# A macaron block on one core: order of the first loads, and of the first steps on VectorE

## The chip, the cores and the metric

The kernel runs on one core of one Trainium2 chip. The metric is the device time of one execution in microseconds (us), and a kernel's figure is the median of several executions. The kernel before takes 212.85 us.

## The reference

The input x has 8 sequences of 512 tokens with 128 features. Three layers follow each other, each with a residual:

```
x = x + 0.5 * ffn(layernorm(x), rhs)
x = x + attention(layernorm(x), Wq, bq, Wk, bk, Wv, bv, Wo, bo, nrope_freq)
x = x + 0.5 * ffn(layernorm(x), rhs)
```

`ffn` is an int8 product: each row of the input is divided by its largest magnitude over 127 and rounded, `rhs` likewise by column; the integer product is multiplied by both scales ("dequantised"). `attention` has two heads of 64 features, and the upper 32 features of q and k of each head are rotated by position-dependent angles that come from `nrope_freq`. A softmax over all 512 keys, the product with v and an output projection with bias follow.

## The kernel before, in words

The kernel is written engine by engine, with semaphores between the engines. Every sequence goes through five stages, and in step s the stages work on different sequences: A is the first ffn (sequence s + 3), L the statistics of the attention's layer norm (s + 2), B the projections, rotation and operand transposes (s + 1), C scores and softmax (s), D the output projection (s - 1), E the second ffn (s - 2). Steps 1 to 7 are written once in `step`, but the start (steps -3 to 0) is written out by hand, in one fixed order for each engine. An engine runs its instructions strictly in the order written, and a wait holds up all that stands behind it there.

Only this start is touched by the change. What it does on each engine, in order:

**SyncE** issues all loads on one queue (L277 to L289): sequence 0 of x (256 KB), the frequency (broadcast to 128 partitions), `rhs`, Wq, Wk, Wv, the bias rows bq and bk (each broadcast to 128 partitions), Wo, bv as a column, the bias row bo (broadcast), and sequence 1 of x. Then it waits for each sequence before it issues the next one (L288). Wq, Wk, Wv, the biases and Wo all count on the semaphore `ld_w3`, and whoever waits for it waits for all eight of them. Both sequence 0 and the later sequences count on `x_loaded`.

**GpSimd** (POOL) makes the identity and other constants, then the first reciprocal standard deviation with a power (L376). Next it waits for all of `ld_w3` and writes `bv_mat` (L447), makes the rotary frequencies with another power, `inv_freq` (L450), and runs `rstd_a(-2)` (sequence 1, for the ffn) and `rstd_l(-2)` (sequence 0, for the attention), each one power on 128x4. Last come `trig`, `cos2` and `sin2` (L455 to L461), which need ScalarE's sines.

**VectorE** (DVE) makes sequence 0's statistics (`stats_a(-3)`), the quantised weight, centres and quantises sequence 0, and finishes the weight scales (`ffn_weight_back`, up to L690). Then come, in this order, `stats_a(-2)` (statistics of sequence 1: L724, L729, L732), `dequantise_a(-3)` (four instructions of L839), `add_a` (the residual, L345), `stats_l(-2)` (the statistics of the result), `rotary_angles` (L662 to L664), `output_constant` (L695, which needs bo's row and a product of TensorE), and `first_rows_l(-2)`, which writes `a_xn` (L739) and needs `rstd_l`. `quantise(-2)` (sequence 1, L794 to L809) follows, and later the bias of q (L783).

**ScalarE** (ACT) copies transposes out of PSUM, makes the sines (L608), and centres sequence 1 (`rows_a(-2)`, L513). **TensorE** (PE) multiplies sequence 0's first ffn (L1101), makes the output constant (L949, needs `bv_mat` and Wo), runs 14 filler products (`keep_clock(14)`, L1045, each recorded as two), and then waits for `a_xn`, transposes it (L1053) and projects q (L1015), transposes sequence 1's quantised rows (L1092), projects k, multiplies sequence 1's ffn (L1101), projects v, and runs 8 more fillers before it transposes the operands of the scores (L1027, needs ScalarE's `q_hi`).

Of the kernel before, what the change touches and what calls it, by code (L numbers as in the profile page):

```python
# [25 lines left out]
def macaron_block(nc, x_d, wq_d, bq_d, wk_d, bk_d, wv_d, bv_d, wo_d, bo_d, freq_d, rhs_d, out_d):  # L26
# [15 lines left out]
    NB, T, E = x_d.shape  # L42
    P = 128
# [8 lines left out]
    x_v = x_d.rearrange("b (p t) e -> b p (t e)", p=P)  # L52
# [3 lines left out]
    with ctx:  # L56
        def sb(name, shape, dt=F32):
            return ctx.enter_context(nc.sbuf_tensor(name, shape, dt))
# [4 lines left out]
        def sem(name):  # L63
            return ctx.enter_context(nc.semaphore(name))
# [8 lines left out]
        b_qk = sb("b_qk", [P, 2, E])  # L73
        bv_col = sb("bv_col", [P, 1])
        bv_mat = sb("bv_mat", [P, P])
        bo_row = sb("bo_row", [P, E])
# [73 lines left out]


        ld_w = sem("ld_w"); ld_w2 = sem("ld_w2"); ld_w3 = sem("ld_w3")
        x_loaded = sem("x_loaded")
        k_pool = sem("k_pool")
        k_dve = sem("k_dve")
        k_act = sem("k_act")
# [46 lines left out]
        FIRST, LAST = -3, NB + 1  # L203
# [5 lines left out]
        def runs(stage, s):  # L209

            if not isinstance(s, int):
                return True
            return 0 <= s + OFFSET[stage] < NB

        def steps(eng, step):


            for s in range(1, LOOP[0]):
                step(s)
            with eng.Fori(*LOOP) as s:  # L220
                step(s)
            for s in range(LOOP[1], LAST):
                step(s)


        def cnt(stage, s, n=1):
            done = s + OFFSET[stage] + 1
            if isinstance(s, int):
                done = min(max(done, 0), NB)
            return done * n  # L230

        def prev(stage, s, n=1):
            return cnt(stage, s - 1, n)


        def rounds(s):
            return s - FIRST + 1

        def after(eng, *users):

            for ran, which, value in users:
                if ran:
                    if not isinstance(value, int) or value > 0:
                        eng.wait_ge(which, value)
                    return

        def apart(eng):


            eng.wait_ge(k_pool, 2)  # L250
# [5 lines left out]
        def half(tiles, j):  # L256

            return tiles[:, j * NT // 2:(j + 1) * NT // 2]
# [12 lines left out]
        def seq(b):  # L271
            return X[:, bass.ds(b * NT, NT), :]


        @block.sync
        def _(sp):
            sp.dma_start(seq(0).rearrange("p t e -> p (t e)"), x_v[0]).then_inc(x_loaded, 16)  # L277
            sp.dma_start(freq[:, :], freq_d.rearrange("(a n) -> a n", a=1).broadcast_to([P, 1])).then_inc(ld_w, 16)
            sp.dma_start(rhs_sb[:, :], rhs_d).then_inc(ld_w2, 16)
            for i, w in enumerate((wq_d, wk_d, wv_d)):  # L280
                sp.dma_start(w_qkv[:, i, :], w).then_inc(ld_w3, 16)
            for i, bias in enumerate((bq_d, bk_d)):
                sp.dma_start(b_qk[:, i, :], bias.rearrange("(a n) -> a n", a=1).broadcast_to([P, E])).then_inc(ld_w3, 16)
            sp.dma_start(w_o[:, :], wo_d).then_inc(ld_w3, 16)
            sp.dma_start(bv_col[:, :], bv_d.rearrange("(n a) -> n a", a=1)).then_inc(ld_w3, 16)
            sp.dma_start(bo_row[:, :], bo_d.rearrange("(a n) -> a n", a=1).broadcast_to([P, E])).then_inc(ld_w3, 16)
            for b in range(1, NB):
                sp.wait_ge(x_loaded, 16 * b)  # L288
                sp.dma_start(seq(b).rearrange("p t e -> p (t e)"), x_v[b]).then_inc(x_loaded, 16)  # L289

            def step(s):
                if runs("B", s):
                    for h in range(H):

                        sp.wait_ge(ak_ok[h], cnt("B", s))
                        after(sp, (True, st_ps[h], cnt("C", s, NT)))
                        sp.dma_start(BK[h][0:HD, :].bitcast(F32), AK[h][0:HD, :].bitcast(F32)).then_inc(bk_ok[h], 16)
                if runs("E", s):
                    sp.wait_ge(res_ok, cnt("E", s))
                    dst = out_v[bass.ds(s - 2, 1)].rearrange("b p n -> (b p) n")  # L300
                    sp.dma_start(dst, seq(s - 2).rearrange("p t e -> p (t e)")).then_inc(stored, 16)

            step(-1)
            step(0)
            steps(sp, step)
            for j in range(2):
                sp.wait_ge(half_res_ok[j], 1)
                sp.dma_start(out_v[NB - 1][:, j * NT // 2 * E:(j + 1) * NT // 2 * E],
                             half(seq(NB - 1), j).rearrange("p t e -> p (t e)")).then_inc(stored, 16)
            sp.wait_ge(stored, 16 * (NB + 1))  # L310
# [31 lines left out]
        def add_a(eng, g, s):  # L342

            eng.wait_ge(f_y_a, cnt("A", s))
            g.tensor_tensor(seq(s + 3), f_y[:, 0:NT, :], seq(s + 3), ALU.add).then_inc(x1_ok, 1)  # L345
# [8 lines left out]
        def _(pool):  # L354
# [18 lines left out]
            def layernorm_rstd(rstd, var, n0, n1, var_ok, rstd_ok, count):  # L373

                pool.wait_ge(var_ok, count)
                g.tensor_tensor(rstd[:, n0:n1], var[:, n0:n1], half_pow[:, n0:n1], ALU.pow).then_inc(rstd_ok, 1)  # L376

            def rstd_a(s):
                after(pool, (True, f_back_ok, rounds(s) - 1))
                layernorm_rstd(f_rstd, f_var, 0, NT, fa_var_ok, fa_rstd_ok, cnt("A", s))  # L380

            def rstd_l(s):

                first = isinstance(s, int) and s == -2
                if not first:
                    pool.wait_ge(floor_ok, 2)
                    pool.wait_ge(a_var_ok, cnt("L", s))
                    g.tensor_tensor(a_negm[:, :], a_mv[:, :, 0], neg_one[:, 0:NT], ALU.mult).then_inc(a_negm_ok, 1)
                after(pool, (True, a_xn_ok, cnt("L", s) - 1))
                layernorm_rstd(a_rstd, a_var, 0, NT, a_var_ok, a_rstd_ok, cnt("L", s))  # L390
                if not first:
                    pool.wait_ge(a_negm_ok, cnt("L", s) - 1)
                    pool.wait_ge(a_rstd_ok, cnt("L", s))
                    g.tensor_tensor(a_shift[:, :], a_negm[:, :], a_rstd[:, :], ALU.mult).then_inc(a_shift_ok, 1)
# [53 lines left out]

            pool.wait_ge(k_dve, K_BASE)
            g.tensor_tensor(inv_freq[:, :], base[:, 3:4].broadcast_to([P, HALF]), expo[:, :], ALU.pow).then_inc(k_pool, 1)  # L450
            rstd_a(-2)
            rstd_l(-2)

            pool.wait_ge(k_act, 2)
            g.tensor_tensor(trig[:, 0], sines[:, 0], sines[:, 0], ALU.mult)  # L455
# [193 lines left out]
        def _(dve):  # L649
            v = nc.vector  # L650

            n = [0]

            def const(ins):
                n[0] += 1
                ins.then_inc(k_dve, 1)
                dve.wait_ge(k_dve, n[0])

            def rotary_angles():

                dve.wait_ge(k_pool, 11)
                const(v.tensor_tensor(angle[:, :, :], pos[:, :, :], inv_freq[:, :].unsqueeze(1).broadcast_to([P, NT, HALF]), ALU.mult))  # L662
                v.tensor_scalar(half_angle[:, 0], angle[:, :, :], math.pi / (T - 1), PI_BELOW, ALU.mult, ALU.min)
                const(v.tensor_scalar(half_angle[:, 1], angle[:, :, :], -math.pi / (T - 1), math.pi / 2, ALU.mult, ALU.add))  # L664
# [27 lines left out]
            def output_constant():  # L692

                dve.wait_ge(k_pe, 4)
                const(v.tensor_tensor(c_out[:, :], M0[:, 0:E], bo_row[:, :], ALU.add))  # L695
# [56 lines left out]
            def stats_a(s):  # L752

                apart(dve)
                dve.wait_ge(x_loaded, cnt("A", s, 16))
                after(dve, (True, f_xn_a, prev("A", s)))
                after(dve, (True, fa_rstd_ok, prev("A", s)))
                statistics(s + 3, f_stats, f_mv, f_var, 0, A_STATS, cnt("A", s))

            def stats_l(s):  # L760

                apart(dve)
                dve.wait_ge(x1_ok, cnt("L", s))
                after(dve, (True, a_shift_ok, prev("L", s) - 1))
                statistics(s + 2, a_stats, a_mv, a_var, 0, L_STATS, cnt("L", s))
# [77 lines left out]
            def dequantise_a(s):  # L843
                dequantise(s, 0, (f_mm_a, cnt("A", s)), M2, f_y_a)
# [4 lines left out]
            def step(s):  # L849
# [6 lines left out]
                if runs("A", s):  # L856
                    stats_a(s)
# [39 lines left out]
            centred_rows(0, 0, (fa_mv_ok, cnt("A", -3)), f_xn_a)  # L897
            quantise(-3)
            ffn_weight_back()
            stats_a(-2)  # L900
            dequantise_a(-3)
            add_a(dve, v, -3)
            stats_l(-2)
            rotary_angles()
            output_constant()
            first_rows_l(-2)
# [372 lines left out]
```

## Time and profile before

| | us |
|---|---|
| median of 3 executions | 212.85 |
| the three executions | 212.84, 212.85, 214.31 |
| the profiled execution | 214.25 |
| its span, from first to last instruction | 212.5 |
| TensorE busy | 190.2 |
| VectorE busy | 170.2 |
| ScalarE busy | 127.7 |
| GpSimd busy | 122.8 |

The span is what the profile's times count in; the device time lies 1.75 us above it. The profiled execution is 1.4 us longer than the median and close to the longest of the three. The mean granted TensorE clock over the span is 0.973 of full speed. Busy time is the union of an engine's instructions; an engine waits where a semaphore or its own queue holds it.

### The profile page before, as it was taken

The page shows a single profiled execution, that of the slowest core. Times are in us where ns is not written, and L with a number is a line of the kernel's source. Part 1 is how long each engine was busy: PE and PEld are TensorE (multiplying, and loading weights), DVE is VectorE, ACT ScalarE, POOL GpSimd, SP SyncE. Part 2 cuts the span into 40 slices and gives each one's busy share as a digit, 9 for nine tenths or more (in the row PEclk, how much of TensorE's full clock was granted, in tenths as well). Part 3 has the DMA queues.
Part 4 walks back from the last instruction along what each step waited for, and adds up shares of the span by engine and source line. Part 5 has one row for each costly group of instructions (what it writes and reads, how often), then busy time and mean ns, then how long its engine had stood idle before and what let it go on. Part 6 is the DMA issues. An engine that isn't in the chain of part 4 may idle for free.

```text
span 212.5 us, 4644 instructions
## 1 busy us (share of the span) xinstructions
PE 190.2 (90%) x1476; PEld 171.9 (81%) x1476; DVE 170.2 (80%) x499; ACT 127.7 (60%) x256; POOL 122.8 (58%) x174
## 2 busy tenths in 40 slices
PE   0284998998999999999999999999999999999862
PEld 0183986797989988898889888988898999898750
DVE  4968696998688878999899989987768765467793
ACT  2033458847757768776877687776776672565201
POOL 5277453996569538847984797487584643003141
PEclk9998599999999999999999999999999999999995
DMA  4623302000200110012001200120021003000111
GB/s 105 79 91 104 96 23 49 2 3 6 45 5 0 25 28 0 0 29 74 0 0 28 71 0 0 35 64 5 0 52 50 0 0 99 3 2 3 51 49 49
DMA packets 5185, 7.03 MB, mean 33 GB/s; under 512 B 944, under 2 KB 2224, under 8 KB 5168
## 3 DMA queue, kind: packets, MB, share of 16 engines
q1 hardware_dynamic: 5168, 6.82, 12.5%
q8 instruction: 9, 0.15, 0.3%
q14 instruction: 8, 0.07, 0.1%
HBM read 2.62 MB, written 2.10 MB: 22 GB/s over the span
## 4 chain that ended last, share of the span: by engine, by line
PE 62%; DVE 21%; issue 7%; DMA 2%; SPq 2%; ACT 2%; DVEq 1%; POOL 0%; ACTq 0%
PE ST L1008 10%; PE M L1015 10%; PE OB L1008 9%; PE SM L963 6%; PE ST L995 5%; PE ST L996 5%; DVE f_y L839 3%; PE M L1079 3%; DVE f_xs L804 3%; DMA X<-in_L_attn_x 2%; DVE q_lo L701 2%; DVE f_amax L794 2%; PE M L1133 2%; PE SM L1037 2%; DVE f_stats L724 2%
## 5 line engine op out<-in xcount | busy, mean ns | idle before, releaser
L701 DVE TENSOR_REDUCE q_lo<-SM 128x1 fp32r<-128x512 f32 x64 | 42.6, 686 | 15.4 <-PE SM L963 15.2
L490 ACT ACTIVATE PT<-ST 128x512 f32<-128x512 f32 x64 | 34.7, 594 | 13.5 <-PE ST L996 13.4
L1008 PEld LDWEIGHTS OB<-V,PT 128*128 128x128 f32 x256 | 31.2, 192 | 1.8 <-issue 0.6
L1008 PE MATMUL ST<-V,PT 128*128 128x66 f32 (+1 forms) x256 | 32.2, 275 | 0.5 <-ACT PT L490 0.5
L1008 PE MATMUL OB<-V,PT 128*128 128x66 f32 (+1 forms) x256 | 32.3, 274 | 0.0
L1008 PEld LDWEIGHTS ST<-V,PT 128*128 128x128 f32 x256 | 30.9, 191 | 0.9 <-ACT PT L490 0.6
L1015 PE MATMUL M<-w_qkv,xnT 128*128 128x128 f32 x192 | 30.2, 298 | 0.7 <-ACT xnT L535 0.7
L376 POOL TENSOR_TENSOR f_rstd<-f_var,half_pow 128x4 f32<-128x4 f32 x16 | 16.8, 1048 | 22.8 <-DVE f_var L732 22.6
L963 PE MATMUL SM<-AK,AQ 128*128 128x512 f32 x64 | 28.9, 459 | 0.5 <-DVE q_lo L701 0.3
L1015 PEld LDWEIGHTS M<-w_qkv,xnT 128*128 128x128 f32 x192 | 26.6, 207 | 1.6 <-ACT xnT L535 1.3
L995 PE MATMUL ST<-AQ,AK 128*128 128x512 f32 x64 | 27.6, 431 | 0.0
L996 PE MATMUL ST<-BQ,BK 65*128 65x512 f32 x64 | 25.4, 396 | 0.0
L513 ACT ACTIVATE f_xn<-X,f_mv 128x128 f32<-128x128 f32 (+1 forms) x56 | 18.3, 394 | 0.6 <-DVE f_mv L729 0.6
L839 DVE SCALAR_TENSOR_TENSOR f_y<-M,f_back,rhs_scale 128x128 f32<-128x128 f32 x60 | 16.6, 342 | 1.6 <-PE M L1107 1.0
L804 DVE SCALAR_TENSOR_TENSOR f_xs<-f_xn,f_inv 128x512 f32<-128x512 f32 x15 | 17.3, 1167 | 0.4
L500 ACT ACTIVATE AQ<-SM 128x512 fp32r<-128x512 f32 x16 | 9.6, 598 | 10.9 <-PE SM L1027 10.9
L724 DVE BATCH_NORM_STATS2 f_stats<-X 128x6 f32<-128x128 f32 (+1 forms) x64 | 13.9, 279 | 2.5 <-POOL bv_mat L447 1.3
L496 ACT ACTIVATE BQ<-M 65x512 fp32r<-65x512 f32 x16 | 9.5, 592 | 9.8 <-PE M L976 9.8
L410 POOL TENSOR_TENSOR f_back<-f_amax,f_rstd 128x4 f32<-128x4 f32 (+1 forms) x13 | 4.3, 331 | 18.9 <-DVE f_amax L794 15.4
L963 PEld LDWEIGHTS SM<-AK,AQ 128*128 128x128 f32 x64 | 12.0, 190 | 2.7 <-DVE q_lo L701 1.8
L322 POOL TENSOR_TENSOR rope_c<-qk,cos 128x256 f32<-128x256 f32 x15 | 10.9, 730 | 5.6 <-DVE qk L783 5.5
L996 PEld LDWEIGHTS ST<-BQ,BK 65*128 65x128 f32 x64 | 12.2, 190 | 1.5
(135 smaller groups left out, 396.5 us busy)
## 6 DMA issues: line engine op xcount, KB each, us to landing
X<-in_L_attn_x SPq DMA_DIRECT2D x8, 256.0 KB, 2.6
BK<-AK SPq DMA_DIRECT2D x16, 128.0 KB, 2.2
out<-X SPq DMA_DIRECT2D x7, 256.0 KB, 2.0
out<-X SPq DMA_DIRECT2D x2, 128.0 KB, 1.8
rhs_sb<-in_L_ffn_rhs SPq DMA_DIRECT2D x1, 64.0 KB, 2.6
w_qkv<-in_L_attn_Wq SPq DMA_DIRECT2D x1, 64.0 KB, 2.2
w_qkv<-in_L_attn_Wk SPq DMA_DIRECT2D x1, 64.0 KB, 2.2
w_qkv<-in_L_attn_Wv SPq DMA_DIRECT2D x1, 64.0 KB, 2.2
```

The lines of the kernel that those rows point to most:

```text
L376: g.tensor_tensor(rstd[:, n0:n1], var[:, n0:n1], half_pow[:, n0:n1], ALU.pow).then_inc(rstd_ok, 1)
L490: a.activation(PT[h][:, kt, :], ST[kt % 2][:, :], ACT.Exp, scale=SCALE).then_inc(exp_ok[h], 1)
L513: last = a.activation(f_xn[:, o + t:o + t + 1, 0:E], tile_of(b, t), ACT.Identity, bias=f_mv[:, o + t, 0:1], scale=-1.0)
L701: v.tensor_reduce(q_lo[:, h, qt, HD:HD + 1], SM[qt % 2][:, :], AX.X, ALU.max, negate=True).then_inc(max_ok[h], 1)
L724: last = v.bn_stats(st[:, o + t, :], tile_of(b, t))
L804: last = v.scalar_tensor_tensor(f_xs[:, o:o + NT, :], f_xn[:, o:o + NT, 0:E], -INT8_MAX, f_inv[:, o:o + NT].unsqueeze(2).broadcast_to([P, ...
L839: last = v.scalar_tensor_tensor(f_y[:, o + t, :], bank[:, t * E:(t + 1) * E], f_back[:, o + t:o + t + 1], rhs_scale[:, :], ALU.mult, ALU.mult)
L963: t_.matmul(SM[qt % 2][:, :], AQ[h][:, qt * P:(qt + 1) * P], AK[h][:, :], start=True, stop=True).then_inc(sm_ps[h], 1)
L995: t_.matmul(ST[kt % 2][:, :], AK[h][:, kt * P:(kt + 1) * P], AQ[h][:, :], start=True, stop=False)
L996: t_.matmul(ST[kt % 2][:, :], BK[h][:, kt * P:(kt + 1) * P], BQ[h][:, :], start=False, stop=True).then_inc(st_ps[h], 1)
L1008: last = t_.matmul(OB[h][:, qt * VW:(qt + 1) * VW], PT[h][:, kt, qt * P:(qt + 1) * P], V[:, bass.ds(b * NT + kt, 1), h, :].rearrange("p t ...
L1015: last = t_.matmul(bank[:, t * E:(t + 1) * E], xnT[:, t * P:(t + 1) * P], w_qkv[:, i, :], start=True, stop=True)
```

## The change

On SyncE's queue sequence 1 moves ahead of Wq, Wk and Wv; Wo and bv's column move ahead of the bias rows; and the three bias rows come last. Sequence 0 gets a semaphore of its own, `x_first`, so that two loads in flight don't share a count; the load of sequence 2 now waits for sequence 1 alone. On VectorE `stats_a(-2)` moves from ahead of `dequantise_a(-3)` to behind `stats_l(-2)`. On GpSimd the two powers change places, `rstd_l(-2)` ahead of `rstd_a(-2)`.

```
-            sp.dma_start(seq(0)..., x_v[0]).then_inc(x_loaded, 16)
+            sp.dma_start(seq(0)..., x_v[0]).then_inc(x_first, 16)
             sp.dma_start(freq[:, :], ...).then_inc(ld_w, 16)
             sp.dma_start(rhs_sb[:, :], rhs_d).then_inc(ld_w2, 16)
+            sp.dma_start(seq(1)..., x_v[1]).then_inc(x_loaded, 16)
             for i, w in enumerate((wq_d, wk_d, wv_d)):
                 sp.dma_start(w_qkv[:, i, :], w).then_inc(ld_w3, 16)
-            for i, bias in enumerate((bq_d, bk_d)):
-                sp.dma_start(b_qk[:, i, :], ...).then_inc(ld_w3, 16)
             sp.dma_start(w_o[:, :], wo_d).then_inc(ld_w3, 16)
             sp.dma_start(bv_col[:, :], ...).then_inc(ld_w3, 16)
-            sp.dma_start(bo_row[:, :], ...).then_inc(ld_w3, 16)
-            for b in range(1, NB):
-                sp.wait_ge(x_loaded, 16 * b)
+            for row, bias in ((b_qk[:, 0, :], bq_d), (b_qk[:, 1, :], bk_d), (bo_row[:, :], bo_d)):
+                sp.dma_start(row, ...).then_inc(ld_w3, 16)
+            for b in range(2, NB):
+                sp.wait_ge(x_loaded, 16 * (b - 1))
                 sp.dma_start(seq(b)..., x_v[b]).then_inc(x_loaded, 16)
...
+            rstd_l(-2)
             rstd_a(-2)
-            rstd_l(-2)
...
             def stats_a(s):
                 apart(dve)
-                dve.wait_ge(x_loaded, cnt("A", s, 16))
+                if isinstance(s, int) and s == FIRST:
+                    dve.wait_ge(x_first, 16)
+                else:
+                    dve.wait_ge(x_loaded, cnt("A", s, 16) - 16)
...
             ffn_weight_back()
-            stats_a(-2)
             dequantise_a(-3)
             add_a(dve, v, -3)
             stats_l(-2)
+            stats_a(-2)
             rotary_angles()
```

## Rows read from the trace of the kernel before

**Rows 1.** The page: busy time by engine, and shares of the chain.

```profile
PE 190.2 (90%) x1476; PEld 171.9 (81%) x1476; DVE 170.2 (80%) x499; ACT 127.7 (60%) x256; POOL 122.8 (58%) x174
PE 62%; DVE 21%; issue 7%; DMA 2%; SPq 2%; ACT 2%; DVEq 1%; POOL 0%; ACTq 0%
```

**Rows 2.** Chain of waits, 0 to 60 us: start, us, what.

```profile
10.63 1.25 issue
11.97 0.88 DVE f_stats L724 x4
...
18.18 1.37 DVE a_xn L739 x4
...
27.31 1.79 PE ST L1045 x16
```

**Rows 3.** Timeline of SyncE's queue: start, us, queue, line, operation.

```profile
2.11 0.43 SPq L281 DMA_DIRECT2D w_qkv<-in_L_attn_Wq  x1
...
5.90 0.43 SPq L289 DMA_DIRECT2D X<-in_L_attn_x  x1
...
11.81 0.35 SPq L289 DMA_DIRECT2D X<-in_L_attn_x  x1
```

**Rows 4.** The page's DMA issues: KB each, median us from issue to landing.

```profile
X<-in_L_attn_x SPq DMA_DIRECT2D x8, 256.0 KB, 2.6
...
bo_row<-in_L_attn_bo SPq DMA_DIRECT2D x1, 64.0 KB, 5.7
```

**Rows 5.** Timeline, 11 to 24 us: start, us, engine, line, operation [idle before <-releaser].

```profile
11.17 0.40 POOL L447 TENSOR_TENSOR bv_mat<-ones,bv_col 128x128 f32<-128x128 f32 x1 [2.44 <-DMA bo_row<-in_L_attn_bo]
...
11.22 0.58 PE L1101 MATMUL M<-rhs_q,f_qt 128*128 128x128 bf16 x4 [0.78 <-ACT f_qt L553]
11.53 2.90 POOL L450 TENSOR_TENSOR inv_freq<-base,expo 128x16 f32<-128x16 f32 x1
...
13.45 1.12 DVE L839 SCALAR_TENSOR_TENSOR f_y<-M,f_back,rhs_scale 128x128 f32<-128x128 f32 x4
14.39 1.01 POOL L376 TENSOR_TENSOR f_rstd<-f_var,half_pow 128x4 f32<-128x4 f32 x1
14.61 0.69 DVE L345 TENSOR_TENSOR X<-f_y,X 128x512 f32<-128x512 f32 x1
15.40 0.87 DVE L724 BATCH_NORM_STATS2 a_stats<-X 128x6 f32<-128x128 f32 x4
...
16.87 0.22 DVE L662 TENSOR_TENSOR angle<-pos,inv_freq 128x64 f32<-128x64 f32 x1
17.04 1.01 POOL L376 TENSOR_TENSOR a_rstd<-a_var,half_pow 128x4 f32<-128x4 f32 x1 [1.64 <-DVE a_var L732]
...
17.45 0.29 DVE L695 TENSOR_TENSOR c_out<-M,bo_row 128x128 f32<-128x128 f32 x1
17.67 1.26 ACT L513 ACTIVATE f_xn<-X,f_mv 128x128 f32<-128x128 f32 x4
...
18.02 0.29 POOL L455 TENSOR_TENSOR trig<-sines 128x64 f32<-128x64 f32 x1
...
20.49 0.82 POOL L461 TENSOR_SCALAR sin<-trig 128x64 f32<-128x64 f32 x1
...
23.23 0.69 DVE L783 TENSOR_TENSOR qk<-M,b_qk 128x512 f32<-128x512 f32 x1 [1.65 <-PE M L1015]
```

**Rows 6.** Stretches, TensorE alone: length, busy (instructions), granted clock, DMA share, GB/s.

```profile
17.60:19.60 2.00, 0.00 (x0) 1.00 0.37 131
...
21.10:23.40 2.30, 2.28 (x12) 0.50 0.37 86
23.40:26.70 3.30, 3.30 (x20) 0.50 0.38 129
```

**Rows 7.** Stretches, fillers of L1045 alone: PE busy, weight loads, granted clock.

```profile
12.00:16.50 4.50, 4.29 (x21) 4.50 (x22) 1.00 0.34 117
16.50:17.60 1.10, 1.07 (x9) 0.88 (x8) 1.00 0.03 7
```

**Rows 8.** The same columns for the projections of L1015, in the steady part.

```profile
118.00:124.00 6.00, 2.15 (x16) 2.02 (x16) 1.00 0.12 44
```

More of the change, by code:

```diff
@@ L152, in macaron_block @@
         ld_w = sem("ld_w"); ld_w2 = sem("ld_w2"); ld_w3 = sem("ld_w3")
-        x_loaded = sem("x_loaded")
+        x_first = sem("x_first"); x_loaded = sem("x_loaded")
         k_pool = sem("k_pool")
@@ L276, in _ @@
         def _(sp):
-            sp.dma_start(seq(0).rearrange("p t e -> p (t e)"), x_v[0]).then_inc(x_loaded, 16)
+            sp.dma_start(seq(0).rearrange("p t e -> p (t e)"), x_v[0]).then_inc(x_first, 16)
             sp.dma_start(freq[:, :], freq_d.rearrange("(a n) -> a n", a=1).broadcast_to([P, 1])).then_inc(ld_w, 16)
             sp.dma_start(rhs_sb[:, :], rhs_d).then_inc(ld_w2, 16)
+            sp.dma_start(seq(1).rearrange("p t e -> p (t e)"), x_v[1]).then_inc(x_loaded, 16)
             for i, w in enumerate((wq_d, wk_d, wv_d)):
                 sp.dma_start(w_qkv[:, i, :], w).then_inc(ld_w3, 16)
-            for i, bias in enumerate((bq_d, bk_d)):
-                sp.dma_start(b_qk[:, i, :], bias.rearrange("(a n) -> a n", a=1).broadcast_to([P, E])).then_inc(ld_w3, 16)
             sp.dma_start(w_o[:, :], wo_d).then_inc(ld_w3, 16)
             sp.dma_start(bv_col[:, :], bv_d.rearrange("(n a) -> n a", a=1)).then_inc(ld_w3, 16)
-            sp.dma_start(bo_row[:, :], bo_d.rearrange("(a n) -> a n", a=1).broadcast_to([P, E])).then_inc(ld_w3, 16)
-            for b in range(1, NB):
-                sp.wait_ge(x_loaded, 16 * b)
+            for row, bias in ((b_qk[:, 0, :], bq_d), (b_qk[:, 1, :], bk_d), (bo_row[:, :], bo_d)):
+                sp.dma_start(row, bias.rearrange("(a n) -> a n", a=1).broadcast_to([P, E])).then_inc(ld_w3, 16)
+            for b in range(2, NB):
+                sp.wait_ge(x_loaded, 16 * (b - 1))
                 sp.dma_start(seq(b).rearrange("p t e -> p (t e)"), x_v[b]).then_inc(x_loaded, 16)
```

## The prediction

> **What bounds the kernel now.** I read the page's busy shares first: TensorE works 90% of the span and holds 62% of the chain that ended last [rows 1]. From about 33 us on it is fed continuously, so a microsecond won at the start is kept only if TensorE's first real work moves, and is worth at most what it moves by. Everything edited lies ahead of 20 us. Next I read the chain of waits over the start [rows 2]. VectorE is out of work at 10.63, waits, and starts sequence 1's statistics at 11.97; an unbroken run of VectorE work follows up to `a_xn` at 18.18. The queue's timeline [rows 3] says why: sequence 1 is issued at 5.90, and the queue issues sequence 2, which waits for it, at 11.81. So it took 5.9 us to land, against a median of 2.6 for loads of x [rows 4], because the broadcast bias rows stand ahead of it. TensorE is empty from 17.6 to 19.6, waiting for `a_xn`, and right behind that gap its granted clock is 0.50, the lower level of 1.2 GHz, until 26.7 [rows 6].
>
> **Part 1, sequence 1 earlier.** It takes the slot at 2.11 (Wq's) and should land near 2.11 + 2.6 = 4.7, long before anybody wants it. The eye-catching number is the wait of 1.35 us on VectorE, but it isn't the gain. With `dequantise_a(-3)` first, the next thing VectorE needs is the product of L1101, which ends at 11.22 + 0.58 = 11.80 [rows 5]; the landing at 11.81 was no later. I take 0.05 for the hand-off, so VectorE resumes at 11.85 instead of 11.97: 0.12 us won. The early landing only makes it possible to put the statistics wherever one likes. Wq to Wo land about one slot (0.47) later and are first wanted at 21: nothing.
>
> **Part 2, statistics behind the residual.** VectorE's work is the same, in another order, so I walk it with the rows' durations and the same hand-offs [rows 5]. `f_y` 11.85 to 12.97, the add from 13.01 to 13.70, `stats_l` from 13.80; from the start of such a statistics block to what follows it is 16.87 - 15.40 = 1.47, so `stats_a(-2)` starts at 15.27 and `angle` at 16.74 (before: 16.87). `c_out` follows 0.58 later at 17.32 and ends at 17.61. `a_xn` started at 18.18 before, because GpSimd's power `a_rstd` ran from 17.04 to 18.05 on a variance ready about 0.08 earlier, at 16.96, 1.56 after its statistics began. Now the variance is ready at 13.80 + 1.56 = 15.36, the power runs 15.45 to 16.46 and is over when `c_out` ends. So `a_xn` starts at 17.62: **0.56 us earlier**, 0.44 from the wait for the power and 0.12 from part 1.
>
> **Part 3, the powers swapped.** Without the swap `rstd_a(-2)`, whose variance now comes at 16.83, would hold up `rstd_l(-2)`. With it `rstd_a` runs 16.9 to 17.9, and `trig` can start when it did (18.02 before, waiting for ScalarE's sines). The chain of cosines and sines ends at 20.49 + 0.82 = 21.3 and is first wanted after q's bias at 23.9: 2.6 us of cover, of which the change takes 0.6 and a full clock another 1.2. Nothing. Sequence 1's centred rows on ScalarE come after the sines and end at 18.93 - 0.13 = 18.80, and VectorE is done with `a_xn` at 17.62 + 1.36 = 18.98: no new wait, and quantising moves up by the same 0.56.
>
> **Part 4, bias rows last.** The last of `ld_w3` is `bo_row`, landed at about 11.13 and followed by `bv_mat` at 11.17 [rows 5]. It moves from the slot before 5.90 to the one at 5.90. With its old 5.7 us [rows 4] it lands at 11.6; at best with the 2.6 of a plain load at 8.5; if the queue is simply drained in order it can't be later than what was last before, 11.8, plus what sequence 2, issued behind it without a pause, adds through shared memory; I take 13 as the far end. I take 11.6, since two of its three neighbours in the queue are the same. Then `bv_mat` ends at 12.05 and `inv_freq` at 14.95, ahead of `rstd_l` (15.4) and of `angle` (16.74). The cover ends at a landing of about 13.15: there `inv_freq` would end at 16.5 and the power at 17.6, just when `a_xn` wants it. TensorE's output constant and the 28 filler products start up to 0.5 later and end at 17.7 to 18.0, before `a_xn` at 19.0. Nothing.
>
> **The sum.** On the path: -0.12 - 0.44 = -0.56, all else 0. What becomes of it depends on the clock. If TensorE stays at the upper level (2.4 GHz), q's bias, the rotation and all behind move by the full 0.56. In the profiled execution it does not: between 21.1 and 26.7 TensorE is busy without a gap at 0.50 [rows 6], and the fillers end at 29.1 right ahead of the first operand transposes [rows 2], so its own queue binds. If the low stretch ends at the same 26.7, work begun 0.56 earlier at half speed gains half of it, 0.28. The three executions of before show two kinds: 212.85 twice, 214.31 once; the profiled one, 214.25, is of the second kind. What a low stretch costs: the eight matmuls of q's projection took 2.08 (most of the 2.28 busy in 21.1 to 23.4), while 16 such take 2.15 at full clock [rows 8], so 8 take 1.08: 1.0 us, and about 0.2 more for the transposes of `a_xn` ahead of them. 1.2 is near the 1.4 between the two kinds, so I read the median 212.85 as an execution without this low stretch. Forecast: 212.85 - 0.56 = **212.3**; for a profiled execution with the low stretch 214.25 - 0.28 = 214.0.
>
> **A rule against the change.** The residual add has two inputs in SBUF, and now lies at 13.0 to 13.7 beside GpSimd's long power `inv_freq`. Before, the same add ran 14.61 to 15.30 beside the power `f_rstd` at 14.39 to 15.40 and took 0.69, as much as q's bias at 23.23 with GpSimd idle [rows 5]: powers on few elements don't hold VectorE. The Trainium skill, "SBUF — State Buffer", section "Who interferes with whom", says otherwise: a VectorE instruction with two SBUF inputs contends with a GpSimd one that reads SBUF, and whichever comes second blocks fully. By that rule this trace's add could not have overlapped the power; the trace disagrees. As a mechanism here it is rival C.
>
> **The rivals.**
> A. *The clock stays up, and more is won.* The empty stretch in front of the clock's fall is 2.0 us; it becomes 19.04 - 17.6 = 1.4, or 1.1 if the fillers end later. If 212.85 still contains part of a low stretch and this ends it, up to another 1.2 goes: 212.3 - 1.2 = 211.1. For: the clock fell just behind this gap. Against: 212.84 and 212.85 look like a floor. The Trainium skill, "TensorE: Matmul & The Clock Gate", section "What's actually happening", says that the gate runs freely and isn't reset by a kernel's start; by that the same kernel meets it differently from run to run, which agrees with two kinds of time before and makes A and B matters of share.
> B. *Most executions of after fall in the low stretch* (the two of three were luck): 214.0 to 213.7.
> C. *The add waits for `inv_freq`.* That ends at 14.43 to 14.95 instead of letting the add start at 13.01: +1.4 to +1.9 on VectorE, against 0.56 won: 212.85 + 0.9 to 1.4 = 213.7 to 214.2, slower than before.
> D. *Bias rows so late that the fillers hold TensorE.* The fillers run at 0.204 each up to 16.5 and 0.119 behind [rows 7] (the page prints 1.00 for both, but the durations differ as the two levels do). If they start later and the rise comes later too, 28 take 5.7. From the landing L of `bo_row`: 0.1 for hand-offs, 0.4 `bv_mat`, about 0.6 for the output constant, 5.7: L + 6.8 against the transposes at 19.0, so it decides from L = 12.2. At L = 13: 0.8 late, plus 1.2 for a low clock behind it, less 0.56: 214.3. Against: three DMAs would have to take 7 us.
> E. *The change does nothing:* the product or the hand-off behind it is late, or `c_out` still ends at 17.7 and `a_xn` runs slower beside GpSimd: 212.85.
>
> **How the numbers follow.** Chances: forecast 0.50 (211.9 to 212.7), A 0.17, B 0.15, C 0.06, D 0.05, E 0.07. The likeliest is 212.3. A reaches down to 211.1, B up to 214.0; leaving out C's and D's tails and the lower edge of A gives 211.2 to 214.0 with 0.85 inside by these cases, no narrower because the two kinds of execution lie 1.4 apart. More than 1% (2.1 us, about what this measurement can tell from no change) faster needs below 210.7: half of A at most, 0.08. More than 1% slower, above 215.0: the worst of D and something unseen, 0.04. Within 1%: 0.88.
>
> **What would show it.** In the profile after: sequence 1 landed before 6 us (the queue's issue of sequence 2 comes right behind the last bias row); no load among VectorE's releasers at 11.9; `f_y` at about 11.85 and the add at 13.0 with 0.69 (C: over 2 with its wait); `a_rstd` at 15.45; `a_xn` at 17.6 with no wait for GpSimd; `bv_mat` by 11.7 (D: over 12.2); the transposes at 19.0; granted clock in 20 to 27 us at 1.00 or 0.50 (A or B). The forecast is wrong if `a_xn` moves by 0.5 and the scores at 33 us don't, or if `a_xn` itself doesn't move.

## The result, and the profile after

The kernel after takes 211.72 us (median of 17 executions, 211.47 to 212.83); the kernel before, run beside it, 213.12 (17 executions, 212.26 to 214.50). The ratio is 0.9932, its 95% interval 0.9914 to 0.9950: 1.4 us, or 0.7%, faster. The forecast was 212.3 and a gain of 0.56, so the time lies in the range of 211.2 to 214.0 and the gain is two and a half times the one in the sum. The profiled executions differ by more, 214.25 against 211.55, because the one of before is of the costlier kind.

The page after: busy time by engine, then the shares of the chain.

```profile
PE 187.6 (89%) x1476; PEld 169.1 (81%) x1476; DVE 170.3 (81%) x499; ACT 127.6 (61%) x256; POOL 123.5 (59%) x174
...
PE 58%; DVE 20%; DMA 7%; issue 7%; SPq 2%; ACT 2%; DVEq 1%; ACTq 0%
```

The instruction counts are those of [rows 1], and VectorE's, ScalarE's and GpSimd's busy times are within 0.7 us of them. TensorE alone got shorter, 190.2 to 187.6, with as many instructions: they ran at another clock. The stretches of TensorE after show where (length, busy, granted clock, DMA share, GB/s):

```profile
17.60:19.60 2.00, 1.95 (x16) 1.00 0.16 53
...
21.00:23.40 2.40, 2.40 (x27) 1.00 0.34 80
23.40:26.70 3.30, 3.11 (x29) 1.00 0.49 130
```

Against [rows 6] the empty stretch is gone, the clock is 1.00 where it was 0.50, and 27 instructions fit into 2.4 us where 12 filled 2.3. The empty stretch before, as the wait of the transposes:

```profile
19.60 0.83 PE L1053 MATMUL M<-ident,a_xn 128*128 128x128 f32 x4 [2.03 <-DVE a_xn L739]
```

The timeline of the same time after (start, us, engine, line, operation, idle before and its releaser):

```profile
12.03 1.13 DVE L842 SCALAR_TENSOR_TENSOR f_y<-M,f_back,rhs_scale 128x128 f32<-128x128 f32 x4 [1.28 <-issue]
12.85 0.40 POOL L447 TENSOR_TENSOR bv_mat<-ones,bv_col 128x128 f32<-128x128 f32 x1 [4.01 <-DMA bo_row<-in_L_attn_bo]
13.19 0.69 DVE L345 TENSOR_TENSOR X<-f_y,X 128x512 f32<-128x512 f32 x1
13.21 3.43 POOL L450 TENSOR_TENSOR inv_freq<-base,expo 128x16 f32<-128x16 f32 x1
...
13.89 5.15 PE L1048 MATMUL ST<-ident 128*128 128x128 f32 x28
...
16.61 1.00 POOL L376 TENSOR_TENSOR a_rstd<-a_var,half_pow 128x4 f32<-128x4 f32 x1
...
17.60 0.29 DVE L695 TENSOR_TENSOR c_out<-M,bo_row 128x128 f32<-128x128 f32 x1
...
17.93 1.12 DVE L739 TENSOR_SCALAR a_xn<-X,a_mv,a_rstd 128x128 f32<-128x128 f32 x4
...
19.10 0.66 PE L1056 MATMUL M<-ident,a_xn 128*128 128x128 f32 x4
...
20.44 1.16 PE L1018 MATMUL M<-w_qkv,xnT 128*128 128x128 f32 x8 [0.69 <-ACT xnT L535]
...
21.64 0.69 DVE L786 TENSOR_TENSOR qk<-M,b_qk 128x512 f32<-128x512 f32 x1 [0.34 <-PE M L1018]
```

(Lines behind 276 are up to 3 higher than before.) Three things are to be seen. `a_xn` starts at 17.93 instead of 18.18 [rows 2] and has no wait left. `bv_mat` starts at 12.85 instead of 11.17 [rows 5], since bo's row lands later, and the fillers behind it run from 13.89 to 19.04, right up to the transposes at 19.10. And the q projection takes 1.16 instead of 2.08, so q's bias comes at 21.64 instead of 23.23. The last of it is the first row maxima, the start of the steady part:

```profile
30.93 2.58 DVE L701 TENSOR_REDUCE q_lo<-SM 128x1 fp32r<-128x512 f32 x4 [0.90 <-PE SM L966]
```

They start at 30.93; in the profiled execution before it was 33.44:

```profile
33.44 2.58 DVE L701 TENSOR_REDUCE q_lo<-SM 128x1 fp32r<-128x512 f32 x4 [1.82 <-PE SM L963]
```

That is 2.5 of the 2.7 us between the spans of 212.5 and 209.8. What is won in the start is kept to the end.

**The kinds of execution of before.** Each execution comes with its mean granted clock, and the times of before fall in three groups by it. Over 70 executions, run beside the first eight experiments: a mean of 0.99 or more, 16 executions, median 211.73; 0.985 to 0.988, 32 executions, median 212.81; 0.973 to 0.981, 22 executions, median 213.97. After has none of its 17 below 0.989, and all but one lie between 211.47 and 211.99. (One, 212.83, has a mean of 0.992; nothing here explains it.) Two of the costlier kinds have a trace: the one of before (mean 0.973) is low from about 20.0 to 26.8, and that of "order only" below (0.988) for a shorter time, from about 21.2 to 24.6. The median of before therefore moves with the mix, 212.62 and 213.10 in the two sets of 35. In the set of 13 beside the last experiment (214.04) it is not the mix alone: its middle and slowest groups have medians of 213.2 and 214.5, 0.4 to 0.5 above those of the others. So levels are compared within a set only. For the 17 executions beside after, no mean clock is on record; their fastest is 212.26, so it is open whether 211.7 was before's fastest level there too.

### The profile page after: what moved, and what is told of

Read it like the earlier page. It is cut to its first block, busy times and chain, and to the rows that moved or that the text cites. A ratio compares the mean times of both kernels' runs of the same rounds, so it can differ in the third digit from the quotient of the medians.

```text
span 209.8 us, 4644 instructions
## 1 busy us (share of the span) xinstructions
PE 187.6 (89%) x1476; PEld 169.1 (81%) x1476; DVE 170.3 (81%) x499; ACT 127.6 (61%) x256; POOL 123.5 (59%) x174
## 3 DMA queue, kind: packets, MB, share of 16 engines
q1 hardware_dynamic: 5168, 6.82, 11.9%
## 4 chain that ended last, share of the span: by engine, by line
PE 58%; DVE 20%; DMA 7%; issue 7%; SPq 2%; ACT 2%; DVEq 1%; ACTq 0%
PE ST L1011 10%; PE OB L1011 9%; PE M L1018 7%; DMA X<-in_L_attn_x 7%; PE SM L966 6%; PE ST L998 5%; PE ST L999 5%; DVE f_y L842 3%; PE M L1082 3%; DVE f_xs L807 3%; DVE q_lo L701 2%; PE M L1136 2%; DVE f_amax L797 2%; PE SM L1040 2%; DVE f_stats L724 2%
## 5 line engine op out<-in xcount | busy, mean ns | idle before, releaser
L1018 PE MATMUL M<-w_qkv,xnT 128*128 128x128 f32 x192 | 27.8, 282 | 0.7 <-ACT xnT L535 0.7
L1018 PEld LDWEIGHTS M<-w_qkv,xnT 128*128 128x128 f32 x192 | 24.4, 191 | 1.4 <-ACT xnT L535 1.1
L724 DVE BATCH_NORM_STATS2 f_stats<-X 128x6 f32<-128x128 f32 (+1 forms) x64 | 13.9, 279 | 1.1 <-DMA X<-in_L_attn_x 0.9
L336 POOL TENSOR_TENSOR q_lo<-qk,q_hi 128x512 fp32r<-128x512 f32 x8 | 10.6, 1328 | 4.8 <-PE M L979 3.9
L999 PEld LDWEIGHTS ST<-BQ,BK 65*128 65x128 f32 x64 | 12.2, 190 | 1.6
```

Of the source, the lines that this page charges most:

```text
L724: last = v.bn_stats(st[:, o + t, :], tile_of(b, t))
L999: t_.matmul(ST[kt % 2][:, :], BK[h][:, kt * P:(kt + 1) * P], BQ[h][:, :], start=False, stop=True).then_inc(st_ps[h], 1)
L1018: last = t_.matmul(bank[:, t * E:(t + 1) * E], xnT[:, t * P:(t + 1) * P], w_qkv[:, i, :], start=True, stop=True)
```

## The experiments

Theory 1: the gain is the clock. TensorE no longer runs empty ahead of 19.6, and so it keeps the upper level through the projections. Theory 2: the gain is VectorE's new order. Theory 3: the gain is sequence 1's early landing. "Empty" below is the time from the fillers' end (the output constant's, where there are no fillers) to the transposes of `a_xn` in the profiled execution; "low" counts executions whose mean clock is 0.988 or less. Before has 2.03 and 54 of 70.

| kernel | median | lowest, highest | before beside it | empty, us | low |
|---|---|---|---|---|---|
| after | 211.72 | 211.47, 212.83 | 213.12 | 0.06 | 0 of 17 |
| fillers 21, else before | 212.25 | 211.85, 213.25 | 213.10 | 0.06 | 5 of 12 |
| loads only | 211.89 | 211.54, 212.96 | 213.10 | 0 | 0 of 12 |
| order only | 212.31 | 211.61, 213.71 | 213.10 | 2.66 | 8 of 12 |
| after, fillers 7 | 213.48 | 212.35, 214.21 | 213.10 | 2.75 | 6 of 12 |
| order only, fillers 20 | 211.61 | 211.42, 212.52 | 212.62 | 0.65 | 2 of 12 |
| after, plain tiles for rows | 212.70 | 211.57, 214.26 | 212.62 | 2.15 | 10 of 12 |
| after, sequence 2 waits | 211.78 | 211.55, 212.08 | 212.62 | 1.57 | 0 of 12 |
| after, fillers 16 | 211.83 | 211.52, 212.28 | 212.62 | 0.59 | 0 of 12 |
| after, no fillers | 213.46 | 212.83, 214.38 | 214.04 | 5.5 | 0 of 10 |

**Only more fillers, nothing reordered.**

```
-            keep_clock(14)
+            keep_clock(21)
```

> The kernel before with 21 instead of 14 filler products ahead of the transposes of a_xn; nothing else. Theory 1 (the gain is the clock: what counts is that TensorE has no empty stretch ahead of 19.6): the fillers end at about 19.2, the granted clock stays at 1.00 from 20 to 27 us, the q bias moves from 23.2 to about 22.0, and the time is 1.0 to 1.4 us below before with a smaller spread. Theory 2 (the gain is the new order of VectorE's work): nothing is reordered here, so the time is that of before within 0.2 us. Theory 3 (the gain is sequence 1's early landing): as theory 2.

Measured 212.25, ratio 0.9955 (0.9931 to 0.9979): 0.85 below before, more than the 0.2 of theories 2 and 3 and less than the 1.0 to 1.4 that I gave theory 1. The two rows of the profiled execution:

```profile
12.05 7.34 PE L1045 MATMUL ST<-ident 128*128 128x128 f32 x42
...
19.45 0.66 PE L1053 MATMUL M<-ident,a_xn 128*128 128x128 f32 x4
```

The fillers end at 19.39, the clock stays up, the q bias starts at 22.00, and the execution takes 211.85 although no load and no VectorE instruction moved. Theories 2 and 3 predicted no change beyond 0.2 and fall as the whole cause. The spread, 1.4, did not shrink to what I expected: five executions at 212.4 to 213.3 have a mean clock of 0.987 or 0.988. 42 recorded fillers are long enough to end behind `a_xn` where the clock first rises late, but why these show a lower mean clock, with hardly any empty stretch in the trace, is left open.

**Only the loads' order.** GpSimd's two powers and VectorE's `stats_a(-2)` are put back to their old places in the kernel after.

```
             ffn_weight_back()
+            stats_a(-2)
             dequantise_a(-3)
...
             stats_l(-2)
-            stats_a(-2)
             rotary_angles()
...
+            rstd_a(-2)
             rstd_l(-2)
-            rstd_a(-2)
```

> Only the new order of the loads, VectorE's and GpSimd's order as before. Theory 1: the last bias row lands at about 12.8 here too, so bv_mat and the fillers start 1.7 us later than before and end at about 19.0, the clock stays at 1.00, and the time is 1.0 to 1.4 us below before. Theory 2: same time as before within 0.2. Theory 3: VectorE's statistics of sequence 1 start at 10.8 instead of 12.0 and the whole gain of 1.4 is here.

Measured 211.89, ratio 0.9941 (0.9912 to 0.9970), 1.2 below before, which theories 1 and 3 both forecast. The trace tells them apart:

```profile
10.85 0.87 DVE L724 BATCH_NORM_STATS2 f_stats<-X 128x6 f32<-128x128 f32 x4
...
12.67 0.40 POOL L447 TENSOR_TENSOR bv_mat<-ones,bv_col 128x128 f32<-128x128 f32 x1 [3.76 <-DMA bo_row<-in_L_attn_bo]
...
13.71 5.92 PE L1048 MATMUL ST<-ident 128*128 128x128 f32 x28
...
16.87 1.01 POOL L376 TENSOR_TENSOR a_rstd<-a_var,half_pow 128x4 f32<-128x4 f32 x1
...
18.02 1.36 DVE L739 TENSOR_SCALAR a_xn<-X,a_mv,a_rstd 128x128 f32<-128x128 f32 x4 [1.17 <-POOL a_rstd L376]
```

The wait on VectorE is gone (10.85 instead of 11.97), and all of it comes back as 1.17 of waiting for GpSimd, where `rstd_l` now stands behind a late `inv_freq` and `rstd_a`. `a_xn` starts at 18.02, 0.16 earlier, and that is no gain: in "fillers 21", where nothing ahead of it was changed, it started at 18.03. What changed for TensorE is that the fillers run on right up to the transposes, which start at 19.47 (the ends of matmuls are modelled, here at 19.63). No execution is low, but four lie at 212.2 to 212.5 and one at 212.96 with a mean of 0.990 to 0.997; no trace of one was taken.

**Only VectorE's and GpSimd's order.** The loads are as before.

```
             ffn_weight_back()
-            stats_a(-2)
             dequantise_a(-3)
...
             stats_l(-2)
+            stats_a(-2)
...
+            rstd_l(-2)
             rstd_a(-2)
-            rstd_l(-2)
```

> Only the new order on VectorE and GpSimd, the loads issued as before. Theory 1: bv_mat stays at 11.2, the fillers end at 17.6, a_xn starts at 17.6 and the transposes at about 19.0: 1.4 us empty, so the clock still falls in many executions; the time is 0.3 to 0.8 us below before and the spread stays over 1 us. Theory 2: the whole gain of 1.4 is here. Theory 3: nothing, since sequence 1 lands at 11.8 as before.

Measured 212.31, ratio 0.9962 (0.9931 to 0.9992). The fillers end at 16.45, because in this execution the clock rose early, and TensorE is empty for 2.66. Its stretches:

```profile
17.60:19.60 2.00, 0.49 (x4) 1.00 0.40 131
...
21.00:23.40 2.40, 2.40 (x16) 0.53 0.31 95
23.40:26.70 3.30, 3.30 (x28) 0.82 0.48 123
```

The clock falls here too, for a shorter time. Four executions at 211.61 to 211.72 kept a mean of 0.991 or more, six lie at 212.3 to 212.5 and two at 213.7. The order alone thus gives 0.8, as theory 1 had it. Held against before of the same set, kind by kind, it gives 0.14 among the executions with a mean of 0.99 or more (211.67 against 211.81, four of each), 0.5 in the middle group (six against 18) and 0.3 in the slowest (two against 13); the rest is the mix, 8 low of 12 instead of 31 of 35.

**After, with half the fillers.**

```
-            keep_clock(14)
+            keep_clock(7)
```

> The kernel after with 7 instead of 14 filler products, so that they end about 1.5 us earlier, near 17.5, and TensorE is empty for 1.6 us ahead of the transposes at 19.1. Theory 1: the clock falls behind the gap in many executions and the time goes back up by 0.7 to 1.4 us over after, with a spread over 1 us. Theories 2 and 3: as after, within 0.2 us.

Measured 213.48: all of the gain is gone with both edits in place, +1.76 over after, more than I expected. The stretches:

```profile
17.60:19.60 2.00, 0.28 (x2) 0.96 0.24 88
...
21.00:23.40 2.40, 2.34 (x13) 0.50 0.33 71
23.40:26.70 3.30, 3.30 (x21) 0.57 0.37 111
```

The loads and the order of after cannot hold the gain by themselves. Six executions at 213.0 to 213.6 have a mean clock of 0.995 or 0.996, which looks like a clock that never fell; the last experiment takes that up.

**The new order and more fillers, with the old loads.** As "order only", and `keep_clock(20)` for `keep_clock(14)`.

> The loads as before, the new order on VectorE and GpSimd, and 20 filler products instead of 14, so that they end near 19.0. Theory 1 (the loads' only part in the gain is that they start the fillers later and so close TensorE's empty stretch): the time is that of after, 211.5 to 211.9, with hardly an execution near 212.4 or 213.7. Theory 3 (the load order itself saves time): it stays near order_only, 212.3.

Measured 211.61, lowest 211.42, ten of twelve below 211.65. Sequence 1 lands as late as before, the bias rows stand where they stood, and the time is that of after:

```profile
12.21 6.37 PE L1045 MATMUL ST<-ident 128*128 128x128 f32 x40
...
17.92 1.25 DVE L739 TENSOR_SCALAR a_xn<-X,a_mv,a_rstd 128x128 f32<-128x128 f32 x4
19.23 0.66 PE L1053 MATMUL M<-ident,a_xn 128*128 128x128 f32 x4 [0.64 <-DVE a_xn L739]
```

This is the plainest form of the case: six more fillers replace the new order of the loads, all but for two low executions at 212.1 and 212.5. Those two, with the five of "fillers 21", are the open end of theory 1. In the traces of these two kernels the fillers start at 12.2 and 12.1, and 7 of 24 executions are low though TensorE is empty for 0.65 and 0.06. In after, "loads only", "sequence 2 waits" and "fillers 16" they start at 13.0 to 13.9, and none of 53 is low, one of them with 1.57 empty. So the time at which the fillers start seems to count beside the gap behind them; no run moves it alone.

**After, with plain tiles in place of the bias rows.**

```
-            for row, bias in (...):
-                sp.dma_start(row, bias....broadcast_to([P, E])).then_inc(ld_w3, 16)
+            for row, plain in ((b_qk[:, 0, :], wq_d), (b_qk[:, 1, :], wk_d), (bo_row[:, :], wo_d)):
+                sp.dma_start(row, plain).then_inc(ld_w3, 16)
```

> The kernel after with the three bias rows loaded as plain 64 KB tiles (rows of the weights instead of the bias, so the numbers computed differ), in place of one row read 128 times. If the broadcast reading is what makes the rows late, the last of them lands near 8.5 to 9 instead of 12.8; bv_mat then starts at about 10.8 at the latest and the fillers at 12.2, and they end at 17.6. Theory 1: the empty stretch of 1.5 us is back, and the time rises to that of order_only, 212.3, with executions at 213.6. Theory 2: as after, 211.7. If the rows are late only for their place in the queue: landing at 12 to 13, time as after.

This kernel leaves out the three biases: rows of the weights stand in their place, so what it computes is not the reference's result, and only its time is of use.

The DMA issues of this kernel (KB each, us to landing), and its fillers and transposes:

```profile
bo_row<-in_L_attn_Wo SPq DMA_DIRECT2D x1, 64.0 KB, 1.9
```

```profile
12.15 4.86 PE L1048 MATMUL ST<-ident 128*128 128x128 f32 x28
...
19.16 0.66 PE L1056 MATMUL M<-ident,a_xn 128*128 128x128 f32 x4 [2.15 <-DVE a_xn L739]
```

The same 64 KB land in 1.9 us instead of 6.9 when they are 128 different rows. So the broadcast reading is what makes the rows late. Everything is on time now, and the gain is gone: 212.70, ratio 1.0032 (1.0005 to 1.0060) over before, with two executions at 211.57 and 212.09 and ten at 212.5 to 214.3. (The profiled execution is one of the two: empty for 2.15, it kept its clock.) Loads that arrive sooner cost about 1 us here.

**After, with sequence 2 held back.**

```
+            sp.wait_ge(ld_w3, 16 * 8)
             for b in range(2, NB):
```

> The kernel after, but SyncE waits for all weights and bias rows before it issues sequence 2. If sequence 2's 256 KB behind the rows are what makes bo's row land at 12.8 instead of the 11.6 that I forecast, it lands near 11.6 here, the fillers end at about 17.9, and by theory 1 the time rises to about 212.2 with a wider spread. If it is the row reads themselves, the landing stays at 12.5 or more and the time at 211.7.

```profile
11.95 5.91 SPq L290 DMA_DIRECT2D X<-in_L_attn_x  x3
12.00 0.40 POOL L448 TENSOR_TENSOR bv_mat<-ones,bv_col 128x128 f32<-128x128 f32 x1 [3.26 <-DMA bo_row<-in_L_attn_bo]
```

The landing is at 11.9, near the 11.6 of the forecast, so sequence 2's reads beside it delay the row. By how much is less sure: with them the same row landed at 12.3 to 12.8 in five traces, 0.4 to 0.9 later than here. The time stayed at 211.78 in spite of 1.57 us empty: my expectation of 212.2 and a wide spread was wrong. Before, with 2.03 us empty, and the plain tiles, with 2.15, had a low stretch in most executions; this one in none of twelve.

**After, with 16 fillers.** `keep_clock(16)` for `keep_clock(14)`.

> The kernel after with 16 filler products instead of 14. In after they end at 19.04, just ahead of the transposes at 19.10. Theory 1: two more cost up to 0.5 us where the clock is up early and up to 0.8 where it is up late, since they now stand in front of the transposes: 212.0 to 212.4. Theory 2 says the same here; the run prices the margin: how much later the fillers may end.

Measured 211.83: 0.1 over after, not the 0.3 to 0.7 expected. In this profiled execution bo's row landed 0.5 earlier than in after's and the 32 ended at 18.60, ahead of the transposes at 19.19. There is margin on that side as well.

**After, without those fillers.** The line `keep_clock(14)` is removed.

> The kernel after without any of the 14 filler products ahead of the transposes of a_xn. It tells what the second level of a_fill7's times is (213.4 to 213.6 with a mean clock on record of 0.996). If the record of the clock only starts at its first change, TensorE is at the lower level from the start here, the q projection's eight matmuls take 2.0 us or more whatever the printed clock, and the time is 213.4 to 214.2 in every execution, with a mean clock on record above 0.99. If the record is complete and the start runs at full clock, the eight take 1.2 us and the time is 211.7 to 212.3.

Measured 213.46, before beside it 214.04. Of the ten executions four lie at 212.8 to 213.0, below the range I gave, four in it, and two above, at 214.28 and 214.38; the mean clock is 0.994 to 0.996 in seven of them and 0.989 or 0.990 in the three slowest, against above 0.99 expected. The stretch of 21 to 23 us, and the row of the q projection in it:

```profile
21.00:23.00 2.00, 2.00 (x10) 1.00 0.30 58
```

```profile
20.96 2.08 PE L1018 MATMUL M<-w_qkv,xnT 128*128 128x128 f32 x8 [0.69 <-ACT xnT L535]
...
24.87 1.11 PE L1018 MATMUL M<-w_qkv,xnT 128*128 128x128 f32 x8
```

The page prints 1.00 over a projection that takes 2.08, the duration under a granted clock of 0.50 before, and over one that takes 1.11. The reading that fits is that the record of the clock has nothing ahead of its first change, and that the page shows full speed there. By the durations TensorE is at the lower level up to that first change, and here it comes while the k projection runs, behind 23.25. The executions of 213.4 with a mean of 0.996 among those with 7 fillers fit this: their low stretch would be the first one, which has no record. (The levels of the two sets differ by 0.4 to 0.5, so the match in time is rough.) No trace of one of them was taken, so for them this is argued, not shown.

## Why the prediction was right, and where it was wrong

**The ladder of VectorE's work (part 2)** held in kind. `a_xn` was to start at 17.62 and started at 17.93: VectorE resumed at 12.03 instead of 11.85 (0.18), and the first of the two statistics blocks took 1.57 from its start to the next one's where I had 1.47 (the second took 1.47). But `a_xn` itself took 1.12 instead of 1.36, so the transposes came at 19.10, against 19.04 forecast. With the clock up in both, the order's worth is the 0.35 us between the transposes of "fillers 21" (19.45) and of after (19.10); the first row maxima start at 31.28 and 30.93, and the spans are 210.1 and 209.8. So about 0.3 of the 0.56 by two traces. Over executions of one set that kept their clock it is less: 211.67 against 211.81 ("order only"), and 211.60 against 211.72 with 20 fillers, ten against twelve. About 0.1 to 0.3, then.

**The landing of sequence 1 (part 1)** was no gain of its own, as predicted. "Loads only" gave VectorE all of the 1.1 us, and it came back as a wait for GpSimd.

**The bias rows (part 4) are the step that failed.** I had bo's row at 11.6, the fillers ending at 17.7 to 18.0, and wrote "nothing". It landed at 12.8, and the fillers ended at 19.04. The delay was inside the cover on GpSimd, as computed, and no chain waited for it. Its effect was on something the sum had no term for: it moved work that nobody needs into the stretch in which TensorE was empty. "Loads only" has this effect without the new order, and is 1.2 faster than before.

**The reading of 212.85 (the sum) is the other.** I took it for an execution without a low stretch because the cost of one, 1.2, matched the distance to 214.3. The groups show that 212.8 already holds one low stretch and 214.0 a longer one; without any, before took 211.7 in those sets. Two executions that agree to 0.01 us were no evidence of a floor. The match was chance, for the price was wrong too: I took it from the profiled execution, which is of the slowest kind, and stopped at q's projection. The clock stayed low through k's and most of v's. The three projections before and after, q, k and v:

```profile
21.12 2.08 PE L1015 MATMUL M<-w_qkv,xnT 128*128 128x128 f32 x8 [0.69 <-ACT xnT L535]
...
23.41 2.02 PE L1015 MATMUL M<-w_qkv,xnT 128*128 128x128 f32 x8
...
25.65 1.65 PE L1015 MATMUL M<-w_qkv,xnT 128*128 128x128 f32 x8
```

```profile
20.44 1.16 PE L1018 MATMUL M<-w_qkv,xnT 128*128 128x128 f32 x8 [0.69 <-ACT xnT L535]
...
21.66 1.11 PE L1018 MATMUL M<-w_qkv,xnT 128*128 128x128 f32 x8
...
22.83 1.11 PE L1018 MATMUL M<-w_qkv,xnT 128*128 128x128 f32 x8
```

The differences are 0.92, 0.91 and 0.54, with 0.17 for the transposes of `a_xn` 2.5 in all, near the 2.2 between the slowest group and the fastest (213.97 - 211.73). And a low stretch was the rule, not the exception: 54 of 70. Rival A, given 0.17, had the mechanism; its 211.1 took the order's 0.56 and a full 1.2 from 212.85. From 211.7 less the order's 0.1 to 0.3 the sum would have been 211.4 to 211.6.

**Luck.** The time lies in the range because that was stretched to hold A and B. The forecast's own case, 211.9 to 212.7 with a chance of 0.50, missed it. One chance did not follow from the cases either: 0.08 for less than 210.7 was called half of A, but A reached no lower than 211.1.

**Rival B** (most executions of after in the low stretch) did not occur, nor did **D**: the row was in D's region (beyond 12.2), but the clock rose at 17.7 while the fillers ran (18 of them took 3.80 us from 13.9 to 17.7, 11 took 1.25 from 17.8 on), and they ended in time by 0.06 us.

**Rival C and the shared port.** The add took 0.69 beside the power, so C is out. But the power paid: it started at 13.21, behind the add's 13.19, and took 3.43, against 2.90 before. Where it starts first, it does not suffer: with sequence 2 held back it ran from 12.36, the add from 13.09, and they took 2.90 and 0.69. "SBUF — State Buffer" of the Trainium skill, section "Who interferes with whom", says that whoever comes second blocks for the whole instruction. The one trace in which VectorE's wide add is first comes near it (0.53 longer, where 0.67 of the add was left), and the ten in which GpSimd's power is first disagree (0.69 for the add in each). I had taken from one row that the two don't meet; it showed one order of the two. `a_rstd` came at 16.61 instead of 15.45 for it and for the late row, still in time for 17.93.

## What to carry to other kernels

Before costing a removed wait, cost the clock: find where the matmul engine runs empty ahead of work on the critical path, and compare the same instructions' durations at both levels. Read the levels off many executions and their mean clock, not off two that agree, and check the durations ahead of the clock's first change, which the mean does not cover. And ask of every moved load which filler or waiting work it shifts: here a load that arrives 5 us sooner made the kernel about 1 us slower, and six more fillers did nearly all that the new load order did.

## What the runs showed of the hardware

- The same small tile, 64 KB, lands in 1.9 us as 128 different rows and in 4.3, 5.7 and 6.9 us as one row read 128 times, three of these in a row (6.0 for the last where sequence 2 is held back).
- The granted clock that the page prints ahead of its first recorded change can't be taken as a reading: a projection of eight matmuls took 2.08 us there and 1.11 later, both under 1.00.
- With TensorE empty for 1.57 us in the profiled execution, none of 12 executions had a mean clock of 0.988 or less; with 2.03 us 54 of 70 had, and with 2.15 us 10 of 12. But so had 5 of 12 with 0.06 us and 2 of 12 with 0.65, both with fillers that start 0.8 to 1.0 us earlier than in the first of these. Which level an execution gets differs from one to the next with the same kernel.
- A power of GpSimd that started 0.02 us behind a two-input add of VectorE took 3.43 us, 0.53 more than elsewhere (one trace); an add that starts behind the power takes its 0.69 all the same (ten traces).
